# Odd relu pairs of a narrow FFN summed by TensorE with diagonal matrices

**Profiler page.** How to read it: one execution, slowest core, us unless ns; L and a number is a source line. 1 busy time by engine, 2 the same in 40 slices (tenths; PEclk the granted TensorE clock), 3 DMA queues, 4 the chain that set the end, 5 groups by cost and what they waited for, 6 DMA issues and landing times.

```text
span 519.7 us, 6930 instructions; the slowest of 8 cores (510.6 to 519.7 us)
## 1 busy us (share of the span) xinstructions
PE 468.0 (90%) x2588; PEld 224.3 (43%) x2588; DVE 361.7 (70%) x699; ACT 270.9 (52%) x472; POOL 145.2 (28%) x151
## 2 busy tenths in 40 slices
PE   0599887998559988999999999999997999999997
PEld 0348734656334312333333332322443645666556
DVE  4954589536786898999999999992356684444335
ACT  3551563276243416778778787879743532222330
POOL 3696169181514000010202021010003332222330
PEclk9988877788556757999999999999998999999999
DMA  7945200000000270050000001000000000000002
GB/s 215 283 76 137 66 1 1 1 0 10 32 0 32 60 92 3 7 80 23 1 23 2 25 0 24 23 1 5 0 1 0 1 1 1 1 1 2 0 1 81
DMA packets 22243, 17.05 MB, mean 33 GB/s; under 512 B 8129, under 2 KB 20802, under 8 KB 22210
## 3 DMA queue, kind: packets, MB, share of 16 engines
q1 hardware_dynamic: 22170, 16.59, 13.6%
q10 hardware_dynamic: 40, 0.03, 0.0%
HBM read 12.16 MB, written 1.05 MB: 25 GB/s over the span
## 4 chain that ended last, share of the span: by engine, by line
PE 74%; DVE 14%; POOL 4%; ACT 3%; issue 2%; DMA 2%; SPq 0%; DVEq 0%; ACTq 0%
PE bank L1045 31%; PE bank L1294 12%; PE bank L1282 11%; PE bank L1221 10%; PE bank L1149 4%; DVE row_max L1646 3%; POOL r L726 2%; DVE r L1438 2%; DVE r L1559 2%; PE bank L1059 1%; POOL rstd L718 1%; DVE bn L1419 1%; DMA x_tok<-in_L_attn_x_dram 1%; PE bank L1304 1%; ACT r L987 1%
## 5 line engine op out<-in xcount | busy, mean ns | idle before, releaser
L1646 DVE TENSOR_REDUCE row_max<-bank 128x1 f32<-128x512 f32 x256 | 156.9, 680 | 8.3 <-PE bank L1221 8.3
L987 ACT ACTIVATE r<-bank 128x512 f32<-128x512 f32 x256 | 131.4, 598 | 30.7 <-PE bank L1282 30.7
L1294 PE MATMUL bank<-r 128*32 128x512 f32 x512 | 68.2, 605 | 0.9 <-ACT r L987 0.8
L803 POOL TENSOR_TENSOR r<-r 128x512 f16<-128x512 f32 x32 | 37.5, 1176 | 78.0 <-ACT r L1007 78.0
L1000 ACT ACTIVATE r<-bank 128x512 f32<-128x512 f32 x32 | 19.0, 597 | 76.0 <-PE bank L1045 76.0
L1718 DVE TENSOR_TENSOR r<-r,bank 128x512 f32<-128x512 f32 x32 | 21.8, 685 | 45.2 <-PE bank L1045 44.0
L1221 PE MATMUL bank<-k_stack,q_stack 128*128 128x512 f16 (+1 forms) x128 | 51.3, 434 | 1.4 <-DVE row_max L1646 1.3
L1282 PE MATMUL bank<-q_stack,k_stack 128*128 128x512 f16 x128 | 50.0, 391 | 1.9 <-DMA q_stack<-mT 1.9
L1045 PE MATMUL bank<-xT,wg_hi 128*128 128x512 f16 x128 | 43.9, 384 | 1.0 <-DVE xT L1458 0.7
L1045 PE MATMUL bank<-xT,wu_hi 128*128 128x512 f16 x128 | 43.3, 379 | 0.0
L1045 PE MATMUL bank<-wd_hi,r 128*128 128x256 f16 x256 | 42.3, 273 | 0.0
(11 more groups left out here) (231 smaller groups left out, 844.1 us busy)
## 6 DMA issues: line engine op xcount, KB each, us to landing
k_stack<-in_L_ffn_Wg_dram SPq DMA_DIRECT2D x1, 2048.0 KB, 12.3
q_stack<-in_L_ffn_Wu_dram SPq DMA_DIRECT2D x1, 2048.0 KB, 12.8
q_stack<-r SPq DMA_DIRECT2D x9, 128.0 KB, 4.7
x_tok<-in_L_attn_x_dram SPq DMA_DIRECT2D x4, 256.0 KB, 4.8
wd_hi<-in_L_attn_w_dram SPq DMA_DIRECT2D x1, 1024.0 KB, 10.6
wd_lo<-in_L_attn_w_dram SPq DMA_DIRECT2D x1, 1024.0 KB, 13.2
r<-in_L_ffn_Wd_dram SPq DMA_DIRECT2D x4, 256.0 KB, 2.7
route<-in_L_ffn_Wd_dram SPq DMA_DIRECT2D x4, 256.0 KB, 2.7
```

The costliest lines, as they stand in the source:

```text
L803: pool.tensor_tensor(h_moe[1][:, of % 2, m, at], silu[:, j % 4, :], h_moe[0][:, of % 2, m, at], ALU.subtract).then_inc(hmoe_lo_done, 1)
L987: act.activation(probs[:, tile % P_SLOTS, :], col_bank((exp_done, tile + 1))[:], ACT.Exp, scale=SCALE).then_inc(exp_done, 1)
L1294: last = pe.matmul(bank[OUT_BANK][32 * hh:32 * hh + 32, :], v_aug[:, jt, GH * g + hh, :], probs[:, (n * GH + hh) % P_SLOTS, :], start=(jt ...
L1646: dve.tensor_reduce(row_max[:, u % 2, it, hh, jb:jb + 1], bank[row_bank_of(n)][:], AX_X, ALU.max)\
```

**Old kernel.**

- time, median of 3 runs: 517.26 us (517.23 to 520.83)
- span of the profiled execution, slowest core: 519.7 us
- spans of the 8 cores in it: 510.6 to 519.7 us
- PE busy: 468.0 us, 90%
- DVE busy: 361.7 us, 70%
- ACT busy: 270.9 us, 52%
- POOL busy: 145.2 us, 28%
- the eight 40ths from 104 to 208 us, PE busy in tenths: 9 8 5 5 9 9 8 8
- the same, DVE: 3 6 7 8 6 8 9 8
- the same, granted clock of TensorE: 8 8 5 5 6 7 5 7

**Reference program.**

```python
s = jnp.einsum('btd,dm->btm', x, Win) + bin_          # 256 -> 64
h = jax.nn.relu(s[..., None] * W1 + b1)               # W1, b1: 64 x 16
g = jnp.einsum('btmh,mh->btm', h, W2) + b2            # W2: 64 x 16
out = jnp.einsum('btm,md->btd', g, Wout) + bout       # 64 -> 256
...
x = x + _L0_attn_ref(_layernorm(x), ...)              # linear attention and a wide FFN (256 -> 1024 -> 256, gelu)
x = x + _L0_ffn_ref(_layernorm(x), ...)               # the narrow FFN above
x = x + _L1_attn_ref(_layernorm(x), ...)              # softmax attention over a latent of 64
x = x + _L1_ffn_ref(_layernorm(x), ...)               # 8 routed experts
```

**Change tried.** The odd pairs no longer go through DVE. POOL makes four diagonal matrices early (the identity times a column of W2, in the place where w1 was staged), and PE adds diagonal times relu for k = 1, 3, 5, 7 in an idle bank, 6 for half 0 and 7 for half 1. DVE sums the even pairs, and `join_sums` adds PE's bank. A relu of an odd pair now waits for PE's product with the pair two before, one of an even pair for DVE's sum.

```diff
--- before.py
+++ after.py
@@ -90,11 +90,13 @@
 
 CENTRED_NORMS = (NORM_IN,)
 HT = TT // IB
+G_BANK = 6
 MH = P // DH
 
 KVS = P + MH
 ROUTE_STEPS = 28
 SCALE = DH ** -0.5
+G_STEPS = PAIRS // 2 + 1
 ZONE_CENTER = 1.0 / math.e
 ZONE_LOWER = 0.5 - math.log(4.0 / 3.0)
 ZONE_UPPER = 0.5
@@ -297,6 +299,8 @@
         s_full = signal("s_full")
         s_done = signal("s_done")
         relu_done = signal("relu_done")
+        diag_made = signal("diag_made")
+        odd_added = signal("odd_added")
         g_done = signal("g_done")
         x_bout_done = signal("x_bout_done")
         fo_full = signal("fo_full")
@@ -365,6 +369,7 @@
         qs_words = qs[:].bitcast(F32).rearrange("p s h n -> p (s h n)")
         rt_words = rt[:].rearrange("p k t e -> p (k t e)")
         wd_words = [part[:].bitcast(F32).rearrange("p e m n -> p (e m n)") for part in wd]
+        w2_diag = wd_words[0][:, 0:PAIRS * P].rearrange("p (k n) -> p k n", k=PAIRS)
 
         class Split:
 
@@ -739,6 +744,11 @@
             for split in small_splits:
                 lo_parts(split)
             lo_parts(split_g)
+            pool.wait_ge(split_1.done, 1)
+            pool.wait_ge(vectors_loaded, ALL_VECTORS)
+            for k in range(1, PAIRS, 2):
+                pool.tensor_scalar(w2_diag[:, k, :], ident[:], w2p[:, k:k + 1], 1.0, ALU.mult, ALU.mult)\
+                    .then_inc(diag_made, 1)
             for t in range(1, TT, 2):
                 pool.wait_ge(rden_done[1], t // 2 + 1)
                 weigh_sums(pool, t, odd_sums[:, t // 2].rearrange("p (c n) -> p c n", c=KC))
@@ -875,7 +885,8 @@
                     act.wait_ge(s_done, i + 1)
                 for k in pairs_of_units:
                     if k >= 2:
-                        act.wait_ge(g_done, i * PAIRS + k - 1)
+                        act.wait_ge(*((odd_added, i * PAIRS // 2 + k // 2) if k % 2 else
+                                      (g_done, i * G_STEPS + k // 2)))
                     act.activation(relu_s[i][:, k % 2, :], s_dup[i], ACT.Relu, bias=b1p[:, k:k + 1],
                                    scale=w1p[:, k:k + 1]).then_inc(relu_done, 1)
 
@@ -1157,8 +1168,13 @@
                 split_product(bank[2 * i][:], cols(win, 0, 2 * M0),
                               x_cols(i * NB, (i + 1) * NB), lows(T_EXPAND, i)).then_inc(s_full, 1)
 
+            def add_odd(i, k):
+                pe.wait_ge(relu_done, i * PAIRS + k + 1)
+                pe.matmul(bank[G_BANK + i][:], w2_diag[:, k, :], relu_s[i][:, 1, :],
+                          start=(k == 1), stop=(k == PAIRS - 1)).then_inc(odd_added, 1)
+
             def expand_out(i):
-                pe.wait_ge(g_done, (i + 1) * PAIRS)
+                pe.wait_ge(g_done, (i + 1) * G_STEPS)
                 for tp in (2 * i, 2 * i + 1):
                     for t in range(2):
                         at = (2 * (tp % 2) + t) * P
@@ -1238,14 +1254,23 @@
             out_ffn(2, 0)
             expand_in(0)
             out_ffn(2, 1)
+            pe.wait_ge(diag_made, PAIRS // 2)
+            add_odd(0, 1)
+            add_odd(0, 3)
             out_ffn(3, 0)
+            add_odd(0, 5)
             out_ffn(3, 1)
+            add_odd(0, 7)
             expand_out(0)
             transposes(NORM_EXPAND, 1)
             expand_in(1)
+            add_odd(1, 1)
+            add_odd(1, 3)
 
             transposes(NORM_PROJECT, 0)
             latent(0)
+            add_odd(1, 5)
+            add_odd(1, 7)
             expand_out(1)
             keys(0)
             queries(0)
@@ -1547,17 +1572,22 @@
                 if n % 2:
                     norm_aggr(NORM_EXPAND, n // 2)
 
-            def sums(i, pairs_of_units):
-
-                for k in pairs_of_units:
+            def sums(i, evens):
+
+                for k in evens:
                     dve.wait_ge(relu_done, i * PAIRS + k + 1)
                     if k == 0:
                         dve.tensor_scalar(g_acc[i], relu_s[i][:, 0, :], w2p[:, 0:1], b2p[:], ALU.mult, ALU.add)\
                            .then_inc(g_done, 1)
                         continue
-                    dve.wait_ge(g_done, i * PAIRS + k)
-                    dve.scalar_tensor_tensor(out=g_acc[i], in0=relu_s[i][:, k % 2, :], scalar=w2p[:, k:k + 1],
+                    dve.wait_ge(g_done, i * G_STEPS + k // 2)
+                    dve.scalar_tensor_tensor(out=g_acc[i], in0=relu_s[i][:, 0, :], scalar=w2p[:, k:k + 1],
                                              in1=g_acc[i], op0=ALU.mult, op1=ALU.add).then_inc(g_done, 1)
+
+            def join_sums(i):
+                dve.wait_ge(odd_added, (i + 1) * PAIRS // 2)
+                dve.wait_ge(g_done, i * G_STEPS + PAIRS // 2)
+                dve.tensor_tensor(g_acc[i], bank[G_BANK + i][:], g_acc[i], ALU.add).then_inc(g_done, 1)
 
             def residual2(tp):
                 pair = slice(2 * tp, 2 * tp + 2)
@@ -1615,22 +1645,23 @@
             residual1(1)
             norm_apply(NORM_EXPAND, 0, x_tok, n_tok)
             xT_los(T_EXPAND, 0)
-            sums(0, range(2))
+            sums(0, (0,))
             ffn_out(2)
-            sums(0, range(2, 5))
+            sums(0, (2, 4))
             residual1(2)
-            sums(0, range(5, 7))
+            sums(0, (6,))
             ffn_out(3)
-            sums(0, range(7, PAIRS))
+            join_sums(0)
             residual1(3)
             norm_apply(NORM_EXPAND, 1, x_tok, n_tok)
             residual2(0)
             xT_los(T_EXPAND, 1)
             residual2(1)
             norm_apply(NORM_PROJECT, 0, x_tok, n_tok)
-            sums(1, range(4))
+            sums(1, (0, 2))
             xT_los(T_PROJECT, 0)
-            sums(1, range(4, PAIRS))
+            sums(1, (4, 6))
+            join_sums(1)
             latent_lo(0)
             residual2(2)
             residual2(3)
```

**Predicted.** No engine full, order binds: PE's out-projection and a DVE and ACT tail in half 0, DVE's work before the expand product in half 1. Losses of 2.0 to 4.0 plus 4.1, about 6.8 us, gave 524.0 us, range 519.5 to 527.5.

**Outcome.** Change in run time: +0.88%.

The changed kernel takes 523.34 us (median of 5 runs, 521.93 to 523.54), the kernel before beside it 517.26 us (5 runs, 516.78 to 520.83). The medians differ by 6.1 us, 1.2%. The ratio on record, from the comparable executions, is smaller: 1.0088, 95% interval [1.0048, 1.0127]. Both say slower, outside the uncertainty, by about 1%. In one of the five executions of the changed kernel and in all those of experiments 1 to 4 the cores of one die ran at a lower granted clock; they are left out of ratios, and from those experiments only stages are read.

The account below looks back on a forecast made before the run.

Parts of the forecast that it names:

- The total: Both halves: losses of 2.0 to 4.0 plus 4.1 us, about 6.8 us, giving 524.0 us.
- Slower by over 1%: Whole kernel: chance 0.74, against 0.22 for within 1% and 0.04 for faster by over 1%.
- Half 1: the transposes behind product 3: Half 1: product 3 waits for relu 3, transposes start 3.0 us late, expand product at 157.0 instead of 152.88.
- the length of a product: PE, both halves: each 512-column f32 product takes 0.95 us at the low clock, 0.6 us where PE is faster.
- Half 0: Out-projections: 2.1 us stall for relu 3, then two products of 1.2 to 1.9 us: 3.3 to 4.0 us.
- nearer 2: Half 0: loss in us on cores where DVE ended later than PE, instead of 3.3 to 4.0.
- Nothing absorbs it: Behind the expand product of half 1 everything is chained, so its 4.1 us delay stays in full.
- strongest way out: Not slower: PE gets full clock some 8 us earlier, half-0 stall hides behind DVE, ending near 517.5 us; within 1%: 0.22.
- Diagonals: Before the halves: making them should fit where GpSimd idles, before 49 us.
- DVE's saving: Each half: four sums of about 0.75 us less, one join of about 0.7 us more, some 2.3 us less work.

Follow-up runs that it names:

- experiments 1 to 4: The changed kernel with transposes ahead of product 3 in half 1, 528.0 us; products reordered in both halves, 527.76; products of 32 columns, 528.85; change in half 0 alone, 528.58.

**Why the prediction was right, and which of its terms were not.**

The main cause: PE works in program order. Its product with a diagonal (product k takes relu k) stands ahead of work that others wait for, and both the wait for its relu and its own length delay that work. From ACT's first pass over `s` of half 0 to the expand product of half 1, the PE work that turns `g_acc` into the output (expand_out), the kernel went from 34.0 to 41.0 us (medians of eight cores). With the products moved behind the work they held up, in both halves, that stretch fell to 38.4 us; with products of 32 columns in the old places to 37.3; with both to 34.3. Neither alone is the cause. Counted on to the first column tile of the attention it went from 75.2 to 81.8 us, 6.6 us, and 6.1 us were measured in the time.

**The total.** Forecast 524.0 us (519.5 to 527.5), measured 523.34. Direction, size and place were right. "Slower by over 1%" had a chance of 0.74. The medians are 1.2% apart, the ratio on record is 1.0088 [1.0048, 1.0127]: whether the loss is over 1% is not settled. That the sum came within 1 us is in part luck, since errors in it cancel, as told below: a product priced too short at the low clock, the later ones at full clock, a gain where none was expected and a loss that stays open.

**Half 1: the transposes behind product 3.** It was said that relu 3 follows the norm, so that product 3 and then the transposes start 3.0 us late, and the expand product 4.1 us late. Measured 3.8 and 4.4 us. Product 3 stood ahead of the transposes for the second attention in PE's program. The mechanism is shown: with the transposes put ahead of product 3 alone, the stage up to them fell from 14.80 to 10.30 us (before the change 11.01). The Trainium skill, page "TensorE: Matmul & The Clock Gate", section "Part 2: What happens when you issue a matmul", says that matmuls stay in program order and only weight loads are pulled ahead. The trace agrees: the transposes' data were ready at 146.70, product 3 waited for its relu until 148.7, and the transposes started at 150.63, when PE was through with it.

**The term that was mis-sized: the length of a product.** It was put at 0.95 us at the low clock and 0.6 us at the faster one, from eight 256-column products in 3.78 us. Those are four products, each shown as two rows. At a granted clock of 0.50 (1.2 GHz) a 512-column f32 product took 1.87 us (148.76 to 150.63), at 1.00 (2.4 GHz) 0.86 to 0.87 us (126.11, 129.60). The halved term made the transposes 0.9 us too early in the forecast. It did not spoil the sum, since products 5 and 7 of half 1 ran at a granted clock of 1.00: each is shown with 1.13 us, its end included, where 0.95 had been set and 1.87 would have been right at the low clock. The Trainium skill, page "FP8 and Floating Point Precision", section "TensorE Precision Notes", has true FP32 as four passes through the array. The trace agrees: f16 products of 512 columns start 0.22 us apart at full clock (116.14, 116.36), the f32 one takes 0.87, four times that.

**Half 0.** Forecast 2.0 to 4.0 us, measured 2.6. It was said that PE, done with the out-projections of pair 2, would stand 2.1 us until relu 3 is there, and that two products ahead of the end of the out-projections come on top. In the changed kernel (core 7) these 2.1 us are there, product 1 filling 0.9 of them and PE idle for 1.25. PE ended the out-projections 4.1 us later on six cores, but before the change DVE had taken them up 1.6 us late anyway, which hid that much: 2.6 us were left, where "nearer 2" had been said for such cores. For core 4, the slowest before, 3.3 to 4.0 us had been said, and there it failed: 2.4 us. DVE hid only 0.25 us on it, but its out-projections had run at a granted clock of 0.81 and now ran at 1.00, which gave back 1.6 us. The forecast had no term for that clock; that the granted clock rose there because of the change is not shown, since six cores had 1.00 before. With the change in half 0 alone this stage was 2.6 us longer than before, and the stages of half 1 were no longer.

**"Nothing absorbs it."** Not quite: from the expand product of half 1 to the next transposes the changed kernel is 1.3 us shorter (7.36 against 8.63). The expand product, four f32 products of 256 columns, took 1.99 us on six cores, at a granted clock of 1.00; before it took 3.7 to 3.8 us at 0.50 to 0.53. In the stage ahead of it the granted clock was 0.50 on all eight cores before and 0.85 to 0.90 in the changed kernel, with PE busy for 64% and 72% of it. The full-length products go with this. In the three kernels that have them in half 1 the expand product ran at 1.00 on 22 of 24 cores; without products there, in the kernel before, with the diagonals alone and with half 0 alone, it ran at 0.50 to 0.53 on 23 of 24; with products of 32 columns at 0.54 to 0.75. That PE gets the full clock earlier was part of what the forecast saw as its strongest way out, worth 6 us or more together with a hidden stall; from the expand product on it gave 1.3. In the stretch after, 1.1 us were lost again: 33.67 us on six cores of the changed kernel, 32.1 to 32.3 on its other two. From 170 to 180 us the clock granted on core 2 was 0.83; in the same place of the kernel with the transposes put first (167 to 177 us, core 4) it was 1.00. All six further kernels show 32.1 to 32.5 us on all cores but one, so it is not settled whether this belongs to the change or to that one execution.

**Diagonals.** Making them was said to fit into GpSimd's idle time. Added alone to the kernel before they gave 517.52 us, ratio 1.0015 [0.9987, 1.0043]. On some cores they do push GpSimd's attention sums, but no loss can be measured.

**DVE's saving.** 2.3 us per half were taken off an engine that was on the path. They showed only with the products out of the way: with the products moved and cut to 32 columns, half 0 was 1.0 us shorter than before the change. Half 1 was still 1.4 us longer (19.84 against 18.45 us from the transposes for `s` to the expand product): the last relu waits for product 5, product 7 for that relu, DVE's join for product 7.

**What to carry to other kernels.**

Before work is moved to an engine that looks idle, look at what stands behind it in that engine's program: an instruction that waits for another engine's fresh result also holds back everything after it, here transposes whose data were ready 3.9 us earlier. Place it behind the work that is ready, and check what then follows the last of the moved pieces, since in half 0 moving them only exchanged one wait for another. Count f32 products in the source, not in the rows, and take their length at the granted clock of the stage: here 1.87 us at 0.50, against 0.75 us for the DVE sum that one replaced.

**What the runs showed of the hardware.**

A 512-column f32 product with a 128x128 f32 stationary is two rows in the profile and takes 0.87 us at a granted clock of 1.00 and 1.87 us at 0.50. Cut to 32 columns it is still shown with 0.4 to 0.6 us when PE had waited for it (0.41 us at 121.19, 0.64 us at 145.45); in a row of other PE work it adds 0.14 us (core 0, product 5 of half 0, 124.22).

The same norm on DVE, four instructions of 256 columns, takes 4.42 us in NORM_PROJECT of half 0, where GpSimd fills memory with memsets at the same time (142.36 to 146.24), and 1.38 us in NORM_EXPAND of half 1 (134.40), where GpSimd is idle. So it is on all eight cores, before and after the change. No run here takes the memsets away, so the cause is not shown. The change left this alone, and the 3.0 us between the two are more than the 2.3 us that it tried to save in that half.
